# Where one image's attention may start behind the channel sums of the image before

## The edit

Each image's first matmuls on the `vps` ring wait for the sum that used their own bank last, where they all waited for the last sum. ACT's first four-chunk Exp of the queries, and DVE's `kvm`, stand behind the fourth channel sum instead of behind the seventh. ACT waits before the first three guesses of den until DVE has read the buffer `yb` that they write.

```diff
     def take(self):
         n, k = len(self.banks), self.k
         self.k += 1
-        last = self.read(k - n) if k >= n else self.before
+        last = self.read(k - n) if k >= n else self.before(k - n) if callable(self.before) else self.before
...
                     start = isinstance(b, int) and b == 0
-                    rv = ring(vps, V_ORDER, V_FIRST, (x1_ready, NCH) if start else (sum_z, NCH * b))
+                    freed, n = (x1_ready, NCH) if start else (sum_z, NCH * b)
+                    rv = ring(vps, V_ORDER, V_FIRST, lambda k: (freed, n + k + 1))
...
-                def query_exps(b):
-                    for c0, c1 in ((0, 4), (4, NCH)):
-                        part = qa[:, c0 * N:c1 * N]
-                        act.wait_ge(q_squared, NCH * b + c1)
-                        nact(part, part, ACT.Exp, bias=const(Wt, "half"), scale=-0.5).then_inc(qp_ready, 1)
+                def query_exps(b, i):
+                    c0, c1 = ((0, 4), (4, NCH))[i]
+                    part = qa[:, c0 * N:c1 * N]
+                    act.wait_ge(q_squared, NCH * b + c1)
+                    nact(part, part, ACT.Exp, bias=const(Wt, "half"), scale=-0.5).then_inc(qp_ready, 1)
...
                     for c in range(NCH):
+                        if c < 3 and not (isinstance(b, int) and b == 0):
+                            act.wait_ge(sum_z, NCH * b - 2 + c)
                         guess("den", c, front, "eps", NCH * b + c + 1, den_log, den_inv)
...
                     for c in range(NCH):
                         guess("sum", c, front, "sum_eps", NCH * b + c + 1, sum_log, sum_inv)
-                    if front:
-                        query_exps(b + 1)
+                        if front and c in (3, NCH - 1):
+                            query_exps(b + 1, c // 4)
...
-                query_exps(0)
+                query_exps(0, 0)
+                query_exps(0, 1)
...
                         newton(chunk(rs, c), bank(front, "sum", c)[0:C, 0:N], C * EPS, yb[:, c % 4, :],
                                tt[:, c % 2, :], sum_t, n).then_inc(sum_z, 1)
-                    if front:
-                        products(b + 1, front)
+                        if front and c == 3:
+                            products(b + 1, front)
```

## What the kernel has to compute

```python
def _phi(t):
    return jnp.exp(GAMMA * (2.0 * t - t * t))
...
x1 = h + x                       # h: 1x1 conv, 3x3 depthwise, 1x1 conv
qkv = _c1(x1, qkv_w)
...
kv = jnp.einsum('bhnd,bhne->bhde', kp, vv)
z = 1.0 / (jnp.einsum('bhnd,bhd->bhn', qp, kp.sum(axis=2)) + EPS)
out = jnp.einsum('bhnd,bhde->bhne', qp, kv) * z[..., None]
out = _c1(out, proj_w, proj_b)
x2 = x1 + out
...
return x2 + mlp_out
# second layer, first lines: channel norm, floor, and division by the channel sum
x_norm = layernorm_cf(x, g1, b1)
x = jnp.maximum(x_norm, EPS)
x = x / jnp.maximum(x.sum(axis=1, keepdims=True), EPS)
```

## The kernel as it stood

| | |
|---|---|
| median of 3 runs | 5073.66 us (5072.41 to 5074.18) |
| the profiled execution | 5074.55 us, its span 5072.8 us |
| PE busy | 4762.8 us, 94% |
| ACT busy | 3974.5 us, 78% |
| DVE busy | 3603.9 us, 71% |
| `mix` | about the first 1080 us |
| PE busy, 380 to 520 us | 124.68 of 140 us |
| DVE busy, 380 to 520 us | 109.62 of 140 us |
| mean granted TensorE clock | 0.969 |

### Its profile

The page is one execution under the profiler, slowest core; times in us unless marked ns, Lnnn a source line. Parts: engine busy times, 40 slices in busy tenths (PEclk is TensorE's granted clock), DMA queues, the critical chain, the costliest instruction groups (busy, mean ns, idle before and its releaser), DMA issues. The chain is left out here.

```text
span 5072.8 us, 71647 instructions
## 1 busy us (share of the span) xinstructions
PE 4762.8 (94%) x23730; PEld 2098.7 (41%) x23730; DVE 3603.9 (71%) x4840; ACT 3974.5 (78%) x4972; POOL 2513.1 (50%) x1767
## 2 busy tenths in 40 slices
PE   4999999869999999999999899999999999996899
PEld 2444444424444444444444344444444444442344
DVE  5888777756777777777777677777777777775554
ACT  2666666648888888888888788888888888885565
POOL 0222222245656655665665665665665566563332
PEclk8999999979999999999999999999999999998899
DMA  2111111033555545445455645455554544544332
GB/s 41 42 43 41 40 43 32 20 59 48 75 75 75 75 73 76 73 73 76 73 74 75 97 72 76 74 75 75 75 75 73 76 73 73 76 74 93 77 78 58
DMA packets 2194309, 338.62 MB, mean 67 GB/s; under 512 B 2176288, under 2 KB 2188864, under 8 KB 2188864
## 3 DMA queue, kind: packets, MB, share of 16 engines
q1 hardware_dynamic: 2192448, 318.47, 39.4%
q10 hardware_dynamic: 1792, 19.27, 1.4%
HBM read 49.74 MB, written 39.22 MB: 18 GB/s over the span
## 5 line engine op out<-in xcount | busy, mean ns | idle before, releaser
L1061 POOL TENSOR_TENSOR nu<-x,y 128x812 f32<-128x812 f32 x600 | 1156.0, 1927 | 1306.3 <-ACT y L1017 1305.6
L1135 DVE TENSOR_TENSOR h<-h,pu 128x406 f32<-128x406 f32 x1200 | 638.2, 573 | 473.1 <-PE pu L958 460.9
L953 PE MATMUL pr<-h,ma 128*64 128x406 f32 x4800 | 934.5, 507 | 39.1 <-DVE nu L1128 19.9
L953 PE MATMUL pu<-nu,mb 128*64 128x406 f32 x4800 | 950.9, 513 | 21.6 <-DVE h L1135 21.5
L958 PE MATMUL pu<-nu,mb 128*64 128x406 f32 x4800 | 950.9, 513 | 0.0
L1128 DVE SCALAR_TENSOR_TENSOR nu<-pr,nu 128x812 f32<-128x812 f32 x600 | 602.4, 1004 | 469.0 <-POOL nu L1061 461.6
L958 PE MATMUL pr<-h,ma 128*64 128x406 f32 x4800 | 931.9, 506 | 0.0
L1013 ACT ACTIVATE y<-pr,cst 128x812 f32<-128x812 f32 x600 | 558.9, 932 | 313.0 <-PE pr L958 313.0
L1123 DVE SCALAR_TENSOR_TENSOR pr<-pr,y 128x812 f32<-128x812 f32 x600 | 602.4, 1004 | 6.3 <-ACT y L1017 6.3
L1015 ACT ACTIVATE y<-y,cst 128x812 f32<-128x812 f32 x600 | 583.6, 973 | 19.6
L1029 ACT ACTIVATE nu<-nu 64x812 f32<-64x812 f32 x600 | 549.8, 916 | 47.8 <-DVE nu L1128 33.5
(11 more groups left out here) (166 smaller groups left out, 5058.4 us busy)
## 6 DMA issues: line engine op xcount, KB each, us to landing
h<-h SPq DMA_DIRECT2D x1152, 210.2 KB, 4.9
xb_scratch<-xp SPq DMA_DIRECT2D x8, 1218.0 KB, 5.7
x<-xb_scratch SPq DMA_DIRECT2D x64, 152.2 KB, 7.2
ha_scratch<-hs SPq DMA_DIRECT2D x64, 152.2 KB, 3.3
ha<-ha_scratch SPq DMA_DIRECT2D x8, 1218.0 KB, 12.1
xin<-in_x ACTq DMA_DIRECT2D x8, 1176.0 KB, 7.4
x<-in_x SPq DMA_DIRECT2D x8, 1176.0 KB, 7.4
x_scratch<-x SPq DMA_DIRECT2D x8, 1176.0 KB, 5.6
```

What stands on the lines that cost most here:

```text
L953: nc.tensor.matmul(banks[half, i], middle(i)[:, half], moving(i, 0), start=True, stop=True, skip_group_check=True)
L1061: P.tensor_tensor(nu[:, (b * PAIRS + k) % NUB, :, :, 0:IA], x[:, b, pair(k)].rearrange("p g (j i) -> p g j i", i=IA), y[:, (b * PAIRS + k) ...
L1135: V.tensor_tensor(item, item, pu[:, i, 0:NA].rearrange("p (j w) -> p j w", w=ROW), ALU.mult).then_inc(update_used, 1)
```

## Timing with the edit

The kernel needs nearly the same time, 0.4% more.

The changed kernel takes 5093.59 us (median of 6 runs, 5090.02 to 5099.16), beside 5073.15 us for the kernel before in the same session (5071.29 to 5077.81). The ratio is 1.004, 95% interval 1.0029 to 1.005: slower by 20.4 us. The profiled execution took 5099.16 us, the longest of the six, and its span is 5097.1 us, 24.3 us over the span of before.

A forecast was written before the change was run, and what follows sets the result against it. Bound: num 2 waits for DVE's division behind xp, then PE runs at half clock. 3.9 us (0.9 + 2.9 and rounding) for each of six images plus 1.2 us for the last: about +25 us, 5098 us, range 5079 to 5107.

The forecast's parts named there:

- The mechanism: Between images: PE does seven matmuls early, waits some 7 us for DVE's division; num 2 later, then half clock: 3.9 us an image.
- Step 1: Start of the next image's attention: key-value matrix ready at about 477.7, not 481.15, so den 0 can start 3.7 us sooner.
- Step 2: num 2 waits for chunk 0's division behind xp, which starts later; num 2 near 490.5 instead of 489.58, +0.9 us an image.
- the order: First query exp, 1.7 us, ahead of guesses five to seven on ACT: 0.9 us an image, 1.2 us for the last.
- Step 3: PE behind the idle time: about 5.9 us of matmuls at half pace, now on the path, cost 2.9 us more an image.
- Step 4: The last image, which has no h1, costs 1.2 us.
- The case for faster: PE's early start keeps the clock high, DVE's shift is absorbed, slow matmuls' 3 us gained in part: 5062 us; faster 0.06.

## Afterwards

### Why the prediction was right, and where its sizes were off

The prediction was 5098 us, 25 us slower; the kernel measured 5093.59 us, 20.4 us slower. The mechanism was right for six of the seven images, the term for the last image was wrong, and how the 20.4 us split between its two causes is known only roughly.

**The main cause.** Per image the change lets TensorE start 3.57 us sooner on the next image's attention, but the third numerator matmul (num 2) needs a PSUM bank that is free only when VectorE has divided the first chunk, and VectorE first does 6.29 us of writes of `xp`. That wait did not move, so TensorE does seven matmuls early and then stands idle, for 7.14 us in the trace. Two costs follow: num 2 starts later than before, since `xp` does, and the matmuls behind the wait run at half clock, on the path. With the full writes of `xp` the change costs 20.4 us; with them cut to one element each, the same change gains 14.9 us (5053.42 against 5068.35 us).

**Step 1: the first matmul of the attention (den 0) starts 3.7 us sooner and it does not matter.** Right. It starts 3.57 us sooner, and the profile then shows the wait of 7.14 us for the first division. In the kernel before, matmuls at half clock filled nearly all of the time until that division (it ended at 489.21 us, and num 2 started at 489.58).

**Step 2: num 2 starts 0.9 us later.** Right in the trace: 0.27 to 1.16 us, mean 0.90. The reason given holds as well: the 1.77 us of the queries' first Exp stand ahead of the last three reciprocal guesses, and `xp` starts 1.20 us later. The prediction had 6.6 us for the order in all, and two runs price it differently. With the wait behind the early matmuls filled by extra matmuls, so that the clock stayed full, the changed kernel took 5084.0 us, 10.1 us above before; less the 2.8 us by which the fill itself held num 2 up, an estimate of 7.3 us is left for the order. With only the Exp moved and the matrix left in its old place the kernel took 5086.31 us, 12.4 us above before (by the interval 6.6 to 16.2 us); there num 2 came 1.27 us later, since it waits for the matrix operations as well, and the last image cost 1.4 us. Whether 6.6 us was too low is thus not shown.

**Step 3: the half clock returns behind the wait, 2.9 us an image.** Right in kind and in size for the profiled execution: a granted clock of 0.50 (1.2 GHz) behind the idle time, and 2.5 to 3.5 us more from num 2 to the last h1 of an image, mean 3.08. With the wait filled by nine extra matmuls the clock stayed at 1.00 behind it, that stretch took 9.8 us again, and the kernel took 5084.0 us, 9.6 us less, although the fill itself made num 2 2.8 us later over the images. An estimate from the medians is thus some 12 us for the clock (9.6 + 2.8), where the one profiled execution, the slowest of its six, shows 18.5 us. The predicted 2.9 us an image, 17.4 us in all, fits that execution and is probably too much for the median. How the other executions split stays open, as each kernel has one trace. The Trainium skill (TensorE: Matmul & The Clock Gate, "What's actually happening") has the half rate as the array's default, which activity releases; the traces agree as far as the filled wait (1.00) and the empty one (0.50 behind it) go, while the changed kernel with `xp` cut shows the clock falling during work, as told below.

**Step 4: the last image costs 1.2 us.** Wrong, and small: it took 0.5 us less. The delay itself came, as VectorE reached that image's projections 1.22 us later, counted from the first guess (30.29 against 29.07 us). But in the kernel before a half-clock stretch fell on the projection matmuls, and VectorE waited for them (0.46 and 0.81 us); after the change they ran at full clock and these waits were gone. The two waits in the trace of the kernel before:

```profile
1001.22 0.68 DVE L711 SCALAR_TENSOR_TENSOR x<-vps,col,x 96x448 f32<-96x448 f32 x1 [0.46 <-PE vps L440]
1002.71 1.45 DVE L711 SCALAR_TENSOR_TENSOR x<-vps,col,x 96x448 f32<-96x448 f32 x2 [0.81 <-PE vps L440]
```

The prediction had put this stretch at nothing. It was right that no clock cost comes to this image: a half-clock stretch stood behind a wait of 5.88 us there too, but VectorE set the pace and never waited for it.

**The case for faster that did not come.** It rested on TensorE's early start keeping the clock high. The kernel before with its 4.23 us idle time filled by five extra matmuls shows how this fails: the seven matmuls ran at full clock, TensorE was done sooner, waited 2.50 us for the same division, and in five of six images the half clock came behind that wait. That kernel took 5080.91 us, 7 us more than before.

### What to carry to other kernels

Before starting an engine sooner, find the first instruction behind the start that waits for something else; here it was the fifth matmul on a ring of four banks (num 2), which takes the bank of the first one, and that bank's reader stood behind 6.29 us of other work on VectorE. If that does not move, the idle time only changes its place, and for TensorE the place counts. In the kernel before, the slow matmuls lay ahead of the wait for the division and held num 2 up by at most 0.8 us in an image (19.05 us behind the first guess, where it came at 18.25 us with full-clock matmuls there). Behind the wait they cost 2.5 to 3.5 us an image. An operation put ahead of a chain on another engine (here a 1.77 us Exp ahead of three guesses) delays everything behind the end of that chain, also where its own result is not what the path needs: `xp` started 1.20 us later.

### What the runs showed of the hardware

The granted clock can fall well after the idle time begins, and even when it is over. In the kernel before it was 1.00 for the first 3 us of the 4.23 us idle time and 0.50 at its end. In the changed kernel with the writes of `xp` cut to one element each, the wait was only 1.93 us, the clock was still 1.00 in it and for the first matmuls behind it, and fell to 0.50 while PE worked without a gap. The windows of the kernel before, and of the changed one with `xp` cut (stretch, length, busy time of PE, PEld, DVE, ACT and POOL, granted clock, DMA):

```profile
477.20:480.20 3.00, 0.00 (x0) 0.00 (x0) 2.90 (x7) 2.94 (x5) 0.00 (x0) 1.00 0.00 0
480.50:481.30 0.80, 0.00 (x0) 0.00 (x0) 0.80 (x4) 0.80 (x2) 0.00 (x0) 0.50 0.00 0
```

```profile
479.40:482.50 3.10, 1.38 (x4) 0.73 (x5) 2.96 (x6) 2.94 (x6) 0.00 (x0) 1.00 0.96 281
482.90:485.80 2.90, 2.90 (x5) 1.14 (x4) 1.78 (x4) 1.75 (x3) 0.00 (x0) 0.50 0.19 76
```

And in the kernel before with its 4.23 us idle time filled, the wait for the division was nearly the same in each image, 2.48 to 2.66 us, but the stretch behind it was longer by anything from 0.1 to 3.4 us. The cost of a wait through the clock is thus not a fixed price. This may be part of why the executions of one kernel differ, which no run here shows: those of the changed kernel spread over 9 us, and 31 of the kernel before over 12 us. The same page of the Trainium skill says, in its section "What's actually happening", that the number of slow matmuls varies between runs of one kernel; here it varies between the images of one run.
